# Graph layer: k rows alone ahead of the gathers, q rows inside the edge loop, biases folded into products

### What is the reference?

```python
h = jnp.maximum(_layernorm(x, axis=-1), 0.0)
eq = h @ Wq + bq
ek = h @ Wk + bk
e = edge_attr_256 @ We + be
m = relu(eq[dst] + ek[src] + e)
ft = segment_sum(m, dst, num_segments=6250)
return x + (ft @ Wr + br)
```

### What was edited?

- The first stage computes k rows only, for 50 blocks in pairs, with `Wk` alone: two transposed blocks per pass of ScalarE and VectorE. x comes in six parts with six rounds of statistics, the first of four blocks. Blocks 0 to 3 come last, and only their q rows are computed there.
- The q rows of blocks 4 to 49 are computed in the first 46 bodies of the edge loop, one block a body: x is loaded again, ScalarE makes h, TensorE transposes it and multiplies it by `Wq`, ScalarE and VectorE split transpose and product in two parts, and the block is stored to the q table. The load of windows waits for the store of earlier bodies.
- bq + bk + be are two more rows of every q window (98 rows in place of 96); br is two rows of one matmul of the output product instead of two matmuls of one row each.
- `send` has 48 columns per tile in place of 128; TensorE's loop takes two bodies per turn; the node sums are cleared by GpSimd in place of VectorE; the output block's parts are made one group earlier in the body.

The core of the diff:

```diff
+NODE_BLOCKS = 50
+NODE_PAIRS = NODE_BLOCKS // 2
+FIRST_PAIRS = 2
+PAIR_ORDER = tuple(range(FIRST_PAIRS, NODE_PAIRS)) + tuple(range(FIRST_PAIRS))
+BLOCK_ORDER = tuple(2 * v + i for v in PAIR_ORDER for i in range(2))
+NORM_PARTS = ((4, 8), (8, 16), (16, 28), (28, 40), (40, NODE_BLOCKS), (0, 4))
+NORM_ENDS = tuple(sum(e - s for s, e in NORM_PARTS[:c + 1]) for c in range(len(NORM_PARTS)))
 NRING = 4
-TURNS = BLOCKS // NRING
-NORM_STEPS = (None, 0, 17)
-STATS_STEPS = NORM_STEPS[2]
-SIDE_TURNS = 6
-PAIRS = NRING // 2
-LOAD_TURNS = SIDE_TURNS + UNROLL
+FIRST_Q = NRING
+Q_BODIES = NODE_BLOCKS - FIRST_Q
...
+NORM_STEPS = (None, 0, 3, 8, 12, 13)
+STATS_AHEAD = 12
+STATS_PER_PAIR = (4, 4, 4) + (3,) * 22
...
-        q_win = sb("q_win", [2 * WIN, 4, D], F32R)
+        q_win = sb("q_win", [2 * WIN + 2, 4, D], F32R)
         rel_row = sb("rel_row", [2 * WIN, 4, GROUP], I16)
-        pick = sb("pick", [2 * WIN, 2, GROUP], F32R)
-        send = sb("send", [LANES, 2, TILES, LANES], F32R)
+        pick = sb("pick", [2 * WIN + 2, 2, GROUP], F32R)
+        send = sb("send", [LANES, 2, TILES, WIN], F32R)
...
+            load_x(0)
+            load_x(1)
...
+            def store_k(i):
+                v = PAIR_ORDER[i]
+                after(sp, s_kcopy, i)
+                sp.dma_start(k_blocks[2 * v:2 * v + 2].rearrange("b p d -> p b d"),
+                             k_out[:, i % NRING, :].rearrange("p (b d) -> p b d", d=D)).then_inc(s_kstore[i % NRING], 16)
...
+            for i in range(NODE_PAIRS):
+                store_k(i)
...
+            def load_next_x(it):
+                source = one_block(x_blocks, it + FIRST_Q)
+                after(sp, s_hq, it - 1)
+                sp.dma_start(xq, source).then_inc(s_xq, 16)
+            def store_next_q(it):
+                if isinstance(it, int):
+                    target = q_blocks[:, it + FIRST_Q].rearrange("s p d -> p s d")
+                else:
+                    target = q_blocks[:, bass.ds(it + FIRST_Q, 1)].rearrange("s a p d -> (a p) s d")
+                after(sp, s_qnhi, it)
+                after(sp, s_qnlo, it)
+                sp.dma_start(target.bitcast(F32), q_next.bitcast(F32)).then_inc(s_qnext, 16)
...
+            for part in range(len(NORM_PARTS)):
+                variance(part)
+                scale_and_shift(part)
...
+            for v in range(NODE_PAIRS - NRING, NODE_PAIRS):
+                k_stored(pool, v)
...
+            def make_h(i):
+                b = 2 * PAIR_ORDER[i]
+                starts = [s for s, _ in NORM_PARTS]
+                if b in starts:
+                    act.wait_ge(s_shift, starts.index(b) + 1)
+                after(act, s_hT, i - 2)
+                for j in range(2):
+                    nc.scalar.activation(hn[:, (2 * i + j) % NRING, :], x_all[:, b + j, :], ACT.Relu,
+                                         bias=shift[:, b + j:b + j + 1], scale=rstd[:, b + j:b + j + 1])\
+                        .then_inc(s_hn, 1)
+            def h_hi(i):
...
+                after(act, s_hT, i)
+                after(act, s_kp, i - 2)
+                nc.scalar.activation(hT2_hi[:, i % 2, :], p_turn[:, i % 2, :], ACT.Copy).then_inc(s_hhi, 1)
+            def copy_k(i):
+                after(act, s_kp, i)
+                k_stored(act, i - NRING)
+                nc.scalar.activation(k_out[:, i % NRING, :], p_sum[:, i % 2, :], ACT.Copy).then_inc(s_kcopy, 1)
...
+            make_h(0)
+            for i in range(NODE_PAIRS):
+                if i + 1 < NODE_PAIRS:
+                    make_h(i + 1)
+                h_hi(i)
+                if i > 0:
+                    copy_k(i - 1)
+                for part in range(1, len(NORM_PARTS)):
+                    if i == NORM_STEPS[part]:
                         deviation(part)
...
-                nc.scalar.activation(sum_rows[:, slot % 2, :], p_sum[:, 0, 0:D], ACT.Copy)\
+                nc.scalar.activation(sum_rows[0:WIN, slot % 2, :], p_sum[0:WIN, 0, 0:D], ACT.Copy)\
...
+            def next_h(it):
+                after(act, s_hqT, it - 1)
+                act.wait_ge(s_xq, (it + 1) * 16)
+                act.sem_inc(s_go_act, 1)
+                nc.scalar.activation(hq, xq, ACT.Relu, bias=shift[:, bass.ds(it + FIRST_Q, 1)],
+                                     scale=rstd[:, bass.ds(it + FIRST_Q, 1)]).then_inc(s_hq, 1)
+            def next_h_high(it):
+                after(act, s_hqT, it)
+                after(act, s_qnp, it - 1)
+                nc.scalar.activation(hT_hi[:, 1, :], p_next, ACT.Copy).then_inc(s_hqhi, 1)
+            def next_q_high(it):
+                after(act, s_qnp, it)
+                if not (isinstance(it, int) and it == 0):
+                    act.wait_ge(s_qnext, it * 16)
+                nc.scalar.activation(q_next[:, 0, :], p_next, ACT.Copy).then_inc(s_qnhi, 1)
...
+                    if u == 0 and q:
+                        next_h(it)
+                    if u == 1 and q:
+                        next_h_high(it)
+                    if u == 3 and q:
+                        next_q_high(it)
...
+            for i in range(NODE_PAIRS):
+                h_lo(i)
+                for part in range(1, len(NORM_PARTS)):
+                    if i == NORM_STEPS[part]:
                         inverse(part)
...
+                for k in range(ready, min(ready + STATS_PER_PAIR[i], NODE_BLOCKS)):
+                    row_statistics(k)
+                ready += STATS_PER_PAIR[i]
...
+                    message_low(it, u)
+                    if u == 1 and q:
+                        next_h_low(it)
+                    if u == 3 and q:
+                        next_q_low(it)
+                    if u == 2:
+                        if not first:
+                            finish(it - 1)
                         ft_low(it)
...
+            def k_product(i):
+                after(pe, s_hhi, i)
+                after(pe, s_hlo, i)
+                after(pe, s_kcopy, i - 2)
+                for j in range(2):
+                    u = (2 * i + j) % NRING
+                    ins = split_product(p_sum[:, i % 2, j * D:(j + 1) * D], turned(hT_hi, u), turned(hT_lo, u),
+                                        wk_hi, wk_lo)
+                ins.then_inc(s_kp, 1)
...
+            for i in range(NODE_PAIRS):
+                if i + 1 < NODE_PAIRS:
+                    turn_h(i + 1)
+                k_product(i)
+            pe.wait_ge(s_blo, 1)
+            for v in range(FIRST_PAIRS):
+                first_q_product(v)
...
-                for n, b in enumerate((br_hi, br_lo)):
-                    nc.tensor.matmul(target, ones[:], b[:], start=(n == 0), stop=False)
-                return split_product(target, lambda h: hT_hi[:, u, h * LANES:(h + 1) * LANES],
-                                     lambda h: hT_lo[:, u, h * LANES:(h + 1) * LANES], wr_hi, wr_lo, start=False)
+                nc.tensor.matmul(target, bias_lanes[:], br_rows[:], start=True, stop=False)
+                return split_product(target, turned(hT_hi, u), turned(hT_lo, u), wr_hi, wr_lo, start=False)
+            def turn_next_h(it):
+                after(pe, s_hq, it)
+                after(pe, s_qnlo, it - 1)
+                for h in range(HALVES):
+                    ins = nc.tensor.transpose(p_next[:, h * LANES:(h + 1) * LANES], hq[:, h * LANES:(h + 1) * LANES],
+                                              ident[:])
+                ins.then_inc(s_hqT, 1)
+            def next_q_product(it):
+                after(pe, s_hqhi, it)
+                after(pe, s_hqlo, it)
+                split_product(p_next, turned(hT_hi, 1), turned(hT_lo, 1), wq_hi, wq_lo).then_inc(s_qnp, 1)
...
+                    if u == 0 and q:
+                        turn_next_h(it)
+                    if u == 2 and q:
+                        next_q_product(it)
...
+            steps(0, first=True, q=True)
+            steps(1, q=True)
+            with pe.Fori(1, Q_BODIES // 2) as it:
+                steps(it * 2, q=True)
+                steps(it * 2 + 1, q=True)
+            steps(Q_BODIES)
+            with pe.Fori(Q_BODIES // 2 + 1, pairs_of_bodies) as it:
+                steps(it * 2 - 1)
+                steps(it * 2)
```

More of the change, by code:

```diff
@@ L190, in gnn_program @@
         s_const = sem("constants_ready")
-        s_x = [sem(f"x_loaded_{c}") for c in range(XPARTS)]
+        s_later = sem("later_constants_ready")
+        s_rsplit = sem("output_weights_split")
+        s_blank = sem("bias_operands_blank")
+        s_x = [sem(f"x_loaded_{c}") for c in range(len(NORM_PARTS))]
+        s_bias = sem("bias_rows_added")
+        s_bhi = sem("bias_hi_ready")
+        s_blo = sem("bias_lo_ready")
+        s_bqrow = sem("bias_rows_in_q_windows")
         s_norm = sem("layernorm_step")
@@ L245, in after, with k_stored @@
             eng.wait_ge(semaphore, n + 1)
-        def stored(eng, stores, b, u):
-            if isinstance(b, int) and b < NRING:
+        def k_stored(eng, i):
+            if i < 0:
                 return
```

(169 more changed lines are left out.)

419 lines of the change are left out of this document (200 added, 219 removed).

### Where does the old version spend its time?

How to read it: one execution, slowest core, us unless ns; L and a number is a source line. 1 busy time by engine, 2 the same in 40 slices (tenths; PEclk the granted TensorE clock), 3 DMA queues, 4 the chain that set the end, 5 groups by cost and what they waited for, 6 DMA issues and landing times.

```text
span 1212.2 us, 33452 instructions
## 1 busy us (share of the span) xinstructions
PE 1125.4 (93%) x8760; PEld 1069.6 (88%) x8760; DVE 948.2 (78%) x1361; ACT 858.8 (71%) x1467; POOL 865.4 (71%) x935
## 2 busy tenths in 40 slices
PE   2989599999999999999999999999999999999997
PEld 1767589999999999999999999999999999999996
DVE  5888478887878787778888787878787878787884
ACT  1666577777777777777777777777777777777772
POOL 4454777777777777777777777777777777777771
PEclk9899899999999999999999999999999999999997
DMA  8779778888888888888888878888888888888871
GB/s 247 259 238 304 237 240 267 256 255 265 247 264 251 263 255 260 256 258 257 247 269 248 271 243 270 245 273 244 269 249 265 251 267 250 264 252 260 253 217 49
DMA packets 166437, 304.11 MB, mean 251 GB/s; under 512 B 30533, under 2 KB 112710, under 8 KB 166422
## 3 DMA queue, kind: packets, MB, share of 16 engines
q1 hardware_dynamic: 126486, 194.84, 48.4%
q0 software_dynamic: 39936, 109.11, 32.9%
HBM read 275.96 MB, written 27.87 MB: 251 GB/s over the span
## 4 chain that ended last, share of the span: by engine, by line
POOL 45%; issue 29%; PE 18%; DVE 3%; DMA 2%; POOLq 1%; ACT 1%; DVEq 0%; SPq 0%; ACTq 0%
POOL k_rows L511 45%; PE p_edge L955 7%; PE p_sum L955 5%; PE p_sum L1033 2%; DMA ft<-in_x 1%; PE p_edge L1010 1%; PE p_turn L964 1%; PE p_turn L955 1%; DVE m_lo L860 1%; PE p_turn L1020 0%; DMA k_rows<-k_table,idx 0%; DMA pre<-in_dst_groups 0%; PE p_turn L1041 0%; DMA range_table<-top_g 0%; POOLq L519 0%
## 5 line engine op out<-in xcount | busy, mean ns | idle before, releaser
L511 POOL DMA_INDIRECT k_rows<-k_table,idx x832 | 808.0, 971 | 256.4 <-issue 243.0
L955 PE MATMUL p_edge<-we_hi,edge_hi 128*128 128x256 f32 x1664 | 481.6, 289 | 49.3 <-DVE m_lo L860 38.6
L955 PE MATMUL p_edge<-we_lo,edge_hi 128*128 128x256 f32 x1664 | 465.3, 280 | 0.0
L955 PE MATMUL p_edge<-we_hi,edge_lo 128*128 128x256 f32 x1664 | 464.9, 279 | 0.0
L853 DVE TENSOR_TENSOR p_edge<-p_edge,k_rows 128x1024 f32<-128x1024 f32 x208 | 256.4, 1233 | 221.1 <-DMA k_rows<-k_table,idx 218.7
L955 PEld LDWEIGHTS p_edge<-we_hi,edge_hi 128*128 128x128 f32 x1664 | 314.5, 189 | 67.1 <-issue 61.1
L623 ACT ACTIVATE m_hi<-p_edge 128x1024 fp32r<-128x1024 f32 x208 | 213.8, 1028 | 192.1 <-DVE p_edge L853 191.7
L955 PEld LDWEIGHTS p_edge<-we_lo,edge_hi 128*128 128x128 f32 x1664 | 315.2, 189 | 0.0
L955 PEld LDWEIGHTS p_edge<-we_hi,edge_lo 128*128 128x128 f32 x1664 | 313.1, 188 | 0.0
L833 DVE TENSOR_TENSOR edge_lo<-edge,edge_hi 128x1024 fp32r<-128x1024 f32 x208 | 253.2, 1218 | 0.9 <-ACT edge_hi L602 0.9
L860 DVE SCALAR_TENSOR_TENSOR m_lo<-p_edge,m_hi 128x1024 fp32r<-128x1024 f32 x208 | 253.0, 1216 | 0.9 <-ACT m_hi L623 0.9
(11 more groups left out here) (103 smaller groups left out, 973.4 us busy)
## 6 DMA issues: line engine op xcount, KB each, us to landing
edge<-in_edges SPq DMA_DIRECT2D x208, 512.0 KB, 4.5
rel_row<-rel_table SPq DMA_DIRECT2D x208, 96.0 KB
q_win<-q_table SPq DMA_DIRECT2D x416, 48.0 KB
q_table<-m_hi SPq DMA_DIRECT2D x52, 256.0 KB, 2.4
k_rows<-k_table,idx POOLq DMA_INDIRECT x832
pre<-in_x SPq DMA_DIRECT2D x55, 128.0 KB
out_rows<-pre SPq DMA_DIRECT2D x55, 128.0 KB, 1.7
ft<-in_x SPq DMA_DIRECT2D x4, 1664.0 KB, 12.7
```

What stands on the lines that cost most here:

```text
L511: nc.gpsimd.indirect_dma_start(out=k_rows[:, slot, j, :], out_offset=None, in_=k_table, in_offset=bass.IndirectOffsetOnAxis(ap=idx[:, slot ...
L955: ins = nc.tensor.matmul(target, a(h), b[:, h, :], start=(start and h == 0 and n == 0), stop=(stop and h == HALVES - 1 and n == 2))
```

### What were the times without the change?

| | us |
|---|---|
| time, median of 3 runs (1202.36 to 1204.64) | 1202.37 |
| the profiled execution, its own time | 1214.1 |
| its span | 1212.2 |
| TensorE (PE) busy | 1125.4 (93%) |
| VectorE (DVE) busy | 948.2 (78%) |
| ScalarE (ACT) busy | 858.8 (71%) |
| GpSimd (POOL) busy | 865.4 (71%) |
| first gather issued, last gather issued (start) | 125.69, 1169.41 |
| DMA busy from 400 to 600 us | 0.84 |

### What happened to the run time?

New time over old: 0.9657, so faster.

| | before | after |
|---|---|---|
| median of 10 runs | 1206.76 us (1202.36 to 1211.09) | 1164.74 us (1161.3 to 1167.58) |
| ratio, 95% interval | | 0.9657 (0.9637 to 0.9677) |
| span of the profiled execution | 1212.2 us | 1166.9 us |
| first gather starts | 125.69 us | 91.56 us |
| last gather ends | 1186.94 us | 1144.91 us |

The change takes 42.0 us off by the medians; the two profiled executions lie 45.3 us apart, since the one of before, with 1214.1 us, took longer than any of the ten runs. The last gather of the kernel before starts at 1185.99 us, not at 1169.41 us as the table ahead of the prediction has it.

The account below looks back on a forecast made before the run. The prediction took GpSimd's gathers to set the end, with ScalarE bounding the first stage and TensorE tying GpSimd in the loop. It summed 1202.4 - 39 + 9 + 3 = 1175 us, range 1157 to 1194.

Parts of the forecast that it names:

- What sets the pace of the loop: Edge loop: GpSimd writes gathers with no real pause, 1.27 us a gather, 20.4 us a body; the last gather sets the end.
- First stage, 39 us forecast: Before the first gather: ScalarE bounds 25 pairs at some 2.5 us each; first gather at about 87 us instead of 125.7.
- some microseconds for rounds of statistics and the last store: First stage: allowance for six statistics rounds and the last store, beside 62 us for the pairs and about 16 us start-up.
- The loop, 9 us more forecast: Edge loop: q work brings TensorE level with GpSimd at about 20.4 us a body; 0.2 us a body lost, 9 us.
- two engines that tie lose a little to each other: Edge loop: TensorE and GpSimd, needing equal time a body, were put to lose 0.2 us a body, 9 us.
- the tie: Edge loop: with the q work TensorE needs as long as GpSimd, about 20.4 us a body.
- Start of the loop, 3 us forecast: First windows of the edge loop: they wait for late q rows, costing 3 us more.
- a gain of 27 us: Whole kernel: the forecast fall from 1202.4 to 1175 us, from 39 us less, 9 more and 3 more.
- 12 us more: Loop and its start: 9 us for the tied engines and 3 us for first windows waiting for late q rows.
- the stated range: Whole kernel: 1157 to 1194 us around the forecast 1175; faster was given a chance of 0.91.
- 1202.4 us: Whole kernel before the change: the time from which the forecast subtracted and added its terms.

### Why the prediction came out right in sum, and where a step was wrong

The main cause of the 42.0 us is that GpSimd's row of 832 gathers, which sets the end, starts 34 us earlier, since only k rows are computed ahead of it: the first gather moved from 125.7 to 91.6 us. With the q half left out of the first stage of the kernel before, and its single blocks and loads of x kept, the first gather came at 96.1 us and the kernel took 1184.99 us where 1209.44 was measured beside it (between executions of one and the same first stage the first gather differs by some 3 us: 125.7 and 122.6). The spans of the two profiled executions divide without remainder: 34.1 us at the start, 1061.3 - 1053.4 = 7.9 us in the stretch of the gathers, 25.3 - 22.0 = 3.3 us behind the last, together 45.3 us, which is 1212.2 - 1166.9. The medians differ by 3.3 us less, and which of the three parts is smaller in most executions is not known.

- **What sets the pace of the loop: right.** The forecast said that GpSimd writes gathers without a real pause and that the last gather sets the end. In both kernels no gather waits noticeably longer than the usual 0.3 us, 0.38 at most.
- **First stage, 39 us forecast, 34.1 measured: right in kind, a little too large.** The forecast had the first gather at 87 us, at about 2.5 us a pair of blocks. The pairs take (87.7 - 19.8) / 24 = 2.8 us, with a wait in them: VectorE stood 7.0 us in its queue for the load of the groups' node ranges, and the pairs behind it stood with it. With that load issued earlier and its use put two pairs later the pairs took 2.5 us, as forecast, the first gather came at 83.4 us instead of 90.6, and the kernel took 1158.59 us where the changed kernel took 1167.74 (medians of four runs each). The forecast had allowed some microseconds for rounds of statistics and the last store, but not for a load that stops an engine's queue.
- **The loop, 9 us more forecast, 7.9 us less measured: wrong in sign.** The step that failed is "two engines that tie lose a little to each other". TensorE did come near the tie, with 198.3 of 200 us busy where it had 193.1, and the gathers' pauses did not grow by it (252.2 us in all, 252.8 before). With all q work taken out of the loop TensorE was busy 189.9 us of 200, and the kernel was not faster but took 1176.55 us, a ratio of 0.9737 to before, where the changed kernel has 0.9657.
- **What the loop gained from** was not in the forecast at all: the time that a single gather takes. A gather that starts while VectorE runs a pass with both inputs in SBUF is longer by what is left of that pass's record, less 0.12 us; any other takes 0.94 to 0.97 us (6644 of 6656 gathers of eight traces fit this within 0.05 us). In the kernel before, VectorE made the low part of the finished output block (both inputs in SBUF) ahead of the low part of the messages, and once a body a gather started 0.07 us after that pass and took 1.17 us. The change put that pass behind, and in the changed kernel a single gather starts under it. With this one line moved in the kernel before, the kernel took 1203.11 us instead of 1209.44, and its gathers from first to last took 1053.5 us, as in the changed kernel (1053.4), instead of 1061.3. With the line put back in the changed kernel it took 1176.22 us, a ratio of 0.974 (0.9702 to 0.9778). Nothing is left over that two bodies per turn, the bias rows or the 48-column sums would have to explain in the gathers' stretch; none of the three was run alone.
- **Start of the loop, 3 us forecast:** the first 12 groups take 64.6 us of gathering instead of 63.5, so 1.1 us, and it is counted in the 7.9 us above. Against the kernel before with that one line moved (61.3 us) it is 3.3 us. Late windows make TensorE wait (its first edge product starts at 102.1 us, 10.6 us after the first gather), but four groups of gathers run ahead of it and hide most of that.
- **Behind the last gather** 3.3 us were gained that the forecast did not name. The last three output products take 4.4 us from the start of the first matmul to the start of the last, where they took 6.6: one bias matmul of two rows stands in each in place of two matmuls of one row. That is 2.1 us of the 3.3.

The forecast was a gain of 27 us, and by the spans 45.3 were measured: the first stage was taken 5 us too well, the loop and its start 20 us too badly (12 us more against 7.9 less), and 3 us at the end were left out. That the time still fell inside the stated range owes something to luck: the loop was wrong by more than half of the forecast gain, and the range was wide enough to hold it. The 1175 us were also counted from 1202.4 us, while ten runs of before have a median of 1206.76.

The Trainium skill, in "SBUF — State Buffer", section "SBUF: two separate sides", says that for a DMA issued from GpSimd's queue the descriptors are written by GpSimd's own cores, and that a pass of VectorE in one of its two-port modes keeps them from the port meanwhile. Which mode a pass runs in no run here shows. The same page, section "Who interferes with whom", says that an instruction of VectorE with two SBUF inputs contends with a GpSimd instruction that reads SBUF. The traces agree: a gather reads its row numbers (`idx`) from SBUF, and it takes 1.17 us where it starts 0.07 us after a `hT_lo` made from two tiles in SBUF, and 0.94 us where it starts under a `hT_lo` of the same size of which one input lies in PSUM. Which of the two starts first decides: with `edge_lo`, which has two SBUF inputs, begun 0.05 us after the gather the gather takes 0.95 us, with `edge_lo` begun 0.28 us before it 1.76 us.

### What carries over to other kernels?

Find the engine whose instructions follow one another without a wait, and count what starts its row earlier or makes one of its instructions shorter. Work that was added to another engine made no gather wait here, even with TensorE busy 99% of the time. When that row is made of gathers from GpSimd, look at the spread of their durations and at which pass VectorE is in when a long one starts: a pass with both inputs in SBUF should not be running then. The order of two passes on VectorE was worth 6 to 10 us here, and the changed kernel's gathers still take 14.9 us more than 832 times 0.945 us. In a stage in which several engines hand blocks on, keep the wait for a small load out of an engine's queue until the load has landed; one of 7 us held up all of them.

### What did the runs show of the hardware that was not expected?

- A gather of 128 rows is written in 0.945 us, and it is longer only where it starts under a pass of VectorE with both inputs in SBUF: in the cases shown 1.17 us with 0.35 us of the pass's record left, 1.06 us with 0.23 us left, 1.76 us with 0.94 us left. A pass that starts after the gather, or that reads one of its inputs from PSUM, leaves it at 0.94 to 0.97 us.
- Taking work out made a kernel slower: without the q rows in the loop a gather took 972 ns on average instead of 954, single ones of the last group of a body up to 1.96 us, because VectorE's passes came later and that gather started under one of them with both inputs in SBUF.
- TensorE stood 11.7 us before the first edge product at 102.1 us; the granted clock was 0.66 in this stretch, 90 to 110 us, and its products followed one another at 0.21 us until 107.2 us, and at 0.12 us from 107.4 us on, which fits 1.2 and then 2.4 GHz. It cost little, since the gathers were ahead. The first edge product after the pause, and the windows of this stretch and the one ahead of it in the changed kernel, with the columns as above:

```profile
102.14 0.55 PE L1084 MATMUL p_edge<-we_hi,edge_hi 128*128 128x256 f32 x1 [11.68 <-DMA q_win<-q_table]
72.00:90.00 18.00, 16.96 (x133) 15.91 (x133) 6.74 (x12) 14.31 (x30) 3.71 (x3) 0.97 0.48 159
90.00:110.00 20.00, 8.32 (x50) 8.14 (x50) 6.66 (x10) 8.12 (x15) 14.18 (x15) 0.66 0.68 198
```
